# Layer 1's casts moved into layer 0's passes, and the attention driven by a table of rows

**Profiler page.** One profiled execution on the slowest core, in us unless ns is written; L12 is line 12 of the kernel. 1 busy time (PEld: TensorE's weight loads), 2 busy tenths in 40 slices (PEclk: granted clock), 3 DMA queues, 4 the chain that ended last, 5 costly groups with the idle time before them and its releaser, 6 DMA issues.

```text
span 2673.7 us, 40642 instructions; the slowest of 8 cores (2641.7 to 2673.7 us)
## 1 busy us (share of the span) xinstructions
PE 2515.3 (94%) x12704; PEld 1167.9 (44%) x12704; DVE 1463.3 (55%) x3409; ACT 880.7 (33%) x1230; POOL 1012.5 (38%) x686
## 2 busy tenths in 40 slices
PE   6889997889999999989999999899999999999998
PEld 2334443434444344434444444344444444444443
DVE  3144344434446575757567755465666667664443
ACT  3333233232112144235315522344235315422420
POOL 0122111111002576557457721220457557744432
PEclk9999998989999999999999999999999999999999
DMA  9399999932984655466535545863646535633432
GB/s 193 40 184 170 155 157 174 179 96 90 241 224 165 172 192 182 177 153 207 185 139 194 207 174 180 205 172 109 227 145 207 194 136 191 211 132 138 153 114 79
DMA packets 129586, 443.97 MB, mean 166 GB/s; under 512 B 11904, under 2 KB 18048, under 8 KB 129376
## 3 DMA queue, kind: packets, MB, share of 16 engines
q1 hardware_dynamic: 99648, 386.84, 42.6%
q0 software_dynamic: 29728, 54.53, 17.0%
HBM read 397.03 MB, written 134.48 MB: 199 GB/s over the span
## 4 chain that ended last, share of the span: by engine, by line
PE 78%; DMA 7%; DVE 7%; issue 4%; ACT 2%; POOL 1%; SPq 1%; DVEq 0%; ACTq 0%; another core or an unknown queue 0%; POOLq 0%
PE PS L490 28%; PE PS L573 23%; PE PS L525 11%; PE PS L389 3%; DMA A<-x_in 3%; PE PS L434 3%; PE PS L410 3%; PE PS L377 2%; PE PS L367 1%; DMA A<-xa 1%; PE PS L456 1%; DMA A<-s_gu 1%; DVE BNS L766 1%; DMA s_gu<-A 1%; DVE BNS L763 1%
## 5 line engine op out<-in xcount | busy, mean ns | idle before, releaser
L490 PE MATMUL PS<-A 128*128 128x512 bf16 x4032 | 888.2, 383 | 25.3 <-DVE A L990 12.2
L573 PE MATMUL PS<-A 128*128 128x512 bf16 x3072 | 670.1, 379 | 0.0
L490 PEld LDWEIGHTS PS<-A 128*128 128x128 bf16 x4032 | 395.4, 99 | 516.1 <-issue 55.4
L573 PEld LDWEIGHTS PS<-A 128*128 128x128 bf16 x3072 | 299.2, 98 | 355.9 <-issue 0.4
L1479 POOL TENSOR_TENSOR A<-A 128x1024 f32<-128x1024 f32 x64 | 150.4, 2351 | 524.3 <-DVE A L1026 524.3
L525 PE MATMUL PS<-A 128*128 128x512 bf16 x1536 | 340.7, 380 | 0.0
L1421 POOL TENSOR_TENSOR A<-A 128x512 bf16<-128x512 f32 x144 | 183.1, 1272 | 301.9 <-DVE A L952 301.9
L1150 ACT ACTIVATE A<-PS 128x512 bf16<-128x512 f32 (+5 forms) x246 | 174.1, 726 | 343.9 <-PE PS L377 129.9
L1410 POOL TENSOR_TENSOR A<-A 128x1024 f32<-128x1024 f32 x32 | 75.2, 2350 | 544.1 <-ACT A L1193 544.1
L525 PEld LDWEIGHTS PS<-A 128*128 128x128 bf16 x1536 | 147.8, 98 | 178.3 <-issue 7.6
L990 DVE SCALAR_TENSOR_TENSOR A<-PS,A 128x512 f32<-128x512 f32 x144 | 99.6, 691 | 195.3 <-PE PS L490 157.3
(11 more groups left out here) (121 smaller groups left out, 2613.1 us busy)
## 6 DMA issues: line engine op xcount, KB each, us to landing
A<-s_gu SPq DMA_DIRECT2D x144, 896.0 KB, 5.1
A<-x_in SPq DMA_DIRECT2D x64, 512.0 KB, 19.3
A<-xa SPq DMA_DIRECT2D x64, 512.0 KB, 6.2
A<-xc SPq DMA_DIRECT2D x64, 512.0 KB, 6.8
s_gu<-A SPq DMA_DIRECT2D x48, 640.0 KB, 5.1
s_gu<-gu POOLq DMA_DIRECT2D x48, 512.0 KB, 65.5
A<-s_gu SPq DMA_DIRECT2D x96, 256.0 KB, 5.9
xa<-A SPq DMA_DIRECT2D x32, 512.0 KB, 14.4
```

Of the source, the lines that this page charges most:

```text
L490: ins = pe.matmul(b, A[:, w + cc * 128:w + (cc + 1) * 128], A[:, x + cc * 512:x + (cc + 1) * 512], start=(fresh and cc == 0), stop=(cc == ...
L573: ins = pe.matmul(b, A[:, H0 + hc * 1024 + t * 128: H0 + hc * 1024 + (t + 1) * 128], A[:, WD0 + hc * 1024 + dh * 512: WD0 + hc * 1024 + (d ...
```

**Old kernel.**

- time, median of 3: 2684.06 us (2668.32 to 2838.52)
- the profiled execution, its span on the slowest core: 2673.7 us
- spans of the eight cores: 2641.7 to 2673.7 us
- PE busy: 2515.3 us, 94%
- DVE / ACT / POOL busy: 55% / 33% / 38%
- A<-x_in, 512 KB, issue to landing, median: 19.3 us
- s_gu<-gu (a cast), issue to landing, median: 65.5 us
- A<-s_gu, 896 KB, issue to landing, median: 5.1 us

**Task.**

```python
for layer in (0, 1):
    x = x + layernorm(attn(layernorm(x)))   # layer 0: causal softmax attention, layer 1: windowed
    x = x + layernorm(ffn(layernorm(x)))    # silu(x @ wg.T) * (x @ wu.T) @ wd.T
# layer 0 attention
q, k, v = x @ Wq.T, x @ Wk.T, x @ Wv.T
out = softmax(where(causal, q @ k.T / 32, -inf)) @ v
# FFN weights are int32, dequantised by 1/127; x is [16, 2048, 1024], hidden 3072
```

**Change tried.** Layer 1's casts (24 halves of 256 rows of `gu`, and five matrices in four pieces each) leave the attention; of the halves, eight were issued at the end of passes 0 and 1 before. All 44 pieces are now issued one by one in the down products of passes 0 to 2 and the groups of passes 1 to 3. The attention's x tiles, values, queries and statistics follow tables by row, and XS0 has eight places. WQ0 moves to make room.

```diff
@@ -38,6 +38,20 @@
          5: [11, 12, 13, 14, 15, 24, 25], 6: [26, 27, 28, 29, 30, 31]}
 TAIL_PASS = 4
 
+X_ROWS = {0: (8, 9), 1: (10, 11), 2: (12, 13), 3: (14, 15), 4: (16,), 5: (17,), 6: (18,), 7: (19,),
+          16: (20, 21), 17: (22, 23), 18: (24, 25), 19: (26,), 20: (27,), 21: (28,), 22: (29,), 23: (30,), 24: (31,),
+          27: (32, 33), 28: (34, 35), 29: (36, 37), 30: (38, 39)}
+V_ROWS = {1: (8, 9), 2: (10, 11), 3: (12, 13), 4: (14, 15), 5: (16,), 6: (17,), 7: (18,), 8: (19,),
+          17: (20, 21), 18: (22, 23), 19: (24, 25), 20: (26,), 21: (27,), 22: (28,), 23: (29,), 24: (30,), 25: (31,)}
+G_ROWS = {n: (n // 4 + 1, (2 * (n % 4), 2 * (n % 4) + 1)) for n in range(16)}
+G_ROWS.update({18: (5, (0, 1, 2, 3)), 19: (5, (4, 5, 6, 7)), 21: (6, (0, 1, 2)), 22: (6, (3, 4, 5)), 23: (6, (6, 7)),
+               25: (7, (0, 1, 2)), 26: (7, (3, 4, 5)), 27: (7, (6, 7))})
+S_ROWS = {0: (16, 17), 1: (18, 19), 2: (20, 21), 3: (22, 23), 4: (24,), 5: (25,), 6: (26,), 7: (27,),
+          16: (28, 29), 17: (30, 31), 26: (32, 33), 27: (34, 35), 28: (36, 37), 29: (38, 39)}
+
+CAST_DOWN = {B: (0, 1, 2, 3, 4, 5) for B in (0, 1, 2)}
+CAST_GROUPS = {1: (3, 5, 8, 10, 13, 15, 18, 20, 22), 2: (3, 5, 8, 10, 13, 15, 18, 20, 22),
+               3: (3, 6, 9, 11, 13, 15, 18, 21)}
 
 DOWN = {B: (7, 0, 1, 2, 3, 4, 5, 6) if B == 3 else tuple(range(8)) for B in range(8)}
 
@@ -118,7 +132,7 @@
 
         def GT0(g):
             return kb(40 + 8 * (g % 2))
-        M0, WV0, WQ0, WK0 = kb(96), kb(112), kb(188), kb(40)
+        M0, WV0, WQ0, WK0 = kb(96), kb(112), kb(128), kb(40)
 
         def P0(n):
             return kb(128 + 4 * (n % 2))
@@ -133,6 +147,8 @@
             return f32(160 + 4 * (t % 4))
 
         def XS0(u):
+            if u < 32:
+                return kb(188 + 2 * (u % 8))
             if u < 40:
                 return kb(176 + 2 * (u % 2))
             return (kb(176), kb(178), kb(158), kb(204))[u % 4]
@@ -464,19 +480,14 @@
                     if n:
                         p_tiles(n - 1)
                     scores(n)
-                    if 4 <= n < 28:
-                        x_tile(n + 4)
-                    if 27 <= n < 31:
-                        x_tile(32 + 2 * (n - 27))
-                        x_tile(33 + 2 * (n - 27))
+                    for t in X_ROWS.get(n, ()):
+                        x_tile(t)
                     if n:
                         weighted(n - 1)
-                    if 5 <= n < 29:
-                        values(n + 3)
-                    if n < 4:
-                        queries(1, range(2 * n, 2 * n + 2))
-                    elif n % 4 == 3 and n < 31:
-                        queries(n // 4 + 1, range(8))
+                    for t in V_ROWS.get(n, ()):
+                        values(t)
+                    if n in G_ROWS:
+                        queries(*G_ROWS[n])
                 p_tiles(31)
                 weighted(31)
 
@@ -854,10 +865,10 @@
 
             def attention():
                 dv.wait_ge(S["consts"], 32)
-                for u in range(0, 8, 2):
+                for u in range(0, 16, 2):
                     x_stats((u, u + 1))
                     normal([("x", u), ("x", u + 1)], 1)
-                    if u % 4 == 2:
+                    if u in (2, 6):
                         for t in range(u - 2, u + 2):
                             x_evac(t)
                 for n in range(33):
@@ -872,12 +883,9 @@
                         nk = 128 * (n % 16 + 1)
                         dv.wait_ge(S["s_ps"], n + 1)
                         dv.reduce_max(NM[:, n % 2:n % 2 + 1], PS[:, 0:nk], axis=AX.X, negate=True).then_inc(S["negmax"], 1)
-                    if 4 <= n < 28:
-                        x_evac(n + 4)
-                    if 27 <= n < 31:
-                        x_evac(32 + 2 * (n - 27))
-                        x_evac(33 + 2 * (n - 27))
-                    us = (n + 6,) if 2 <= n < 26 else (32 + 2 * (n - 26), 33 + 2 * (n - 26)) if 26 <= n < 30 else ()
+                    for t in X_ROWS.get(n, ()):
+                        x_evac(t)
+                    us = S_ROWS.get(n, ())
                     if us:
                         x_stats(us)
                     if n:
@@ -1139,7 +1147,9 @@
 
                 cnt, rs, nb = R[("x", u)]
                 ac.wait_ge(S["nb"], cnt)
-                if 2 <= u < 40:
+                if 8 <= u < 32:
+                    wait_fill(ac, ("X", u - 8))
+                elif 34 <= u < 40:
                     wait_fill(ac, ("X", u - 2))
                 elif u >= 44:
                     wait_fill(ac, ("X", u - 4))
@@ -1176,15 +1186,20 @@
                         b = wait_fill(ac, ("M", cc, hf))
                         copy(("M", cc, hf), A[:, M0 + cc * 1024 + hf * 512: M0 + cc * 1024 + (hf + 1) * 512], bank(b),
                              scale=QK_SCALE)
-                queries(0, range(8))
+                        if hf == 1 and cc % 2:
+                            normalise(8 + cc // 2)
+                for dc in range(8):
+                    queries(0, (dc,))
+                    if dc % 2:
+                        normalise(12 + dc // 2)
                 for n in range(33):
                     if n < 32:
                         nk = 128 * (n % 16 + 1)
                         ac.wait_ge(S["negmax"], n + 1)
                         ac.activation(out=A[:, P0(n):P0(n) + nk], in_=PS[:, 0:nk], func=AF.Exp, bias=NM[:, n % 2:n % 2 + 1],
                                       accum_out=LS[:, n % 2:n % 2 + 1]).then_inc(S["exp"], 1)
-                    if 5 <= n < 29:
-                        values(n + 3)
+                    for t in V_ROWS.get(n, ()):
+                        values(t)
                     if n:
                         cnt, rs, nb = R[("o", n - 1)]
                         ac.wait_ge(S["nb"], cnt)
@@ -1192,13 +1207,10 @@
                             ac.wait_ge(S["xadd"], n - 2)
                         ac.activation(out=Y(n - 1), in_=PS[:, 2048:3072], func=AF.Identity, scale=rs, bias=nb
                                       ).then_inc(S["o_apply"], 1)
-                    us = (n + 6,) if 2 <= n < 26 else (32 + 2 * (n - 26), 33 + 2 * (n - 26)) if 26 <= n < 30 else ()
-                    for u in us:
+                    for u in S_ROWS.get(n, ()):
                         normalise(u)
-                    if n < 4:
-                        queries(1, range(2 * n, 2 * n + 2))
-                    elif n % 4 == 3 and n < 31:
-                        queries(n // 4 + 1, range(8))
+                    if n in G_ROWS:
+                        queries(*G_ROWS[n])
 
             def x_evac(u):
                 b = wait_fill(ac, ("X", u))
@@ -1369,11 +1381,18 @@
 
 
         def gpsimd_program(po):
-            def cast_raw(l, i):
-                for to in (0, 3584):
-                    of = to and 1024
-                    po.dma_start(out=s_gu[l][i * 256:(i + 1) * 256, to:to + 1024],
-                                 in_=gu[l][i * 256:(i + 1) * 256, of:of + 1024]).then_inc(S["wraw%d" % l], 16)
+            def cast_half(l, i, h):
+                to, of = ((0, 0), (3584, 1024))[h]
+                po.dma_start(out=s_gu[l][i * 256:(i + 1) * 256, to:to + 1024],
+                             in_=gu[l][i * 256:(i + 1) * 256, of:of + 1024]).then_inc(S["wraw%d" % l], 16)
+
+            def cast_piece(p):
+                if p < 24:
+                    cast_half(1, p // 2, p % 2)
+                else:
+                    w, r = divmod(p - 24, 4)
+                    po.dma_start(out=s_l1w[w][r * 256:(r + 1) * 256, :], in_=l1w[w][r * 256:(r + 1) * 256, :],
+                                 max_dma_last_dim=4096).then_inc(S["cast_w"], 16)
 
             def input_sums(B, p):
 
@@ -1398,13 +1417,8 @@
                     po.dma_start(out=A[:, dst:dst + 8192].rearrange("p (c d) -> p c d", d=1024)[:, :, lo:hi],
                                  in_=src.rearrange("(c p) d -> p c d", p=128)[:, :, lo:hi]).then_inc(S[sem], 16)
                 for n in range(32):
-                    if n < 24 and n % 2 == 0:
-                        cast_raw(0, n // 2)
-                    if n % 5 == 3 and n < 25:
-                        po.dma_start(out=s_l1w[n // 5][:, :], in_=l1w[n // 5][:, :], max_dma_last_dim=4096
-                                     ).then_inc(S["cast_w"], 16)
-                    if n < 16 and n % 2:
-                        cast_raw(1, n // 2)
+                    if n < 24:
+                        cast_half(0, n // 2, n % 2)
                     po.wait_ge(S["xr_in%d" % (n % 4)], 16 * (n // 4 + 1))
                     po.wait_ge(S["o_apply"], n + 1)
                     po.tensor_tensor(out=XR(n), in0=Y(n), in1=XR(n), op=ALU.add).then_inc(S["xadd"], 1)
@@ -1468,6 +1482,8 @@
                     if g:
                         hidden(B, g - 1)
                     chain_gamma(B, g)
+                    if g in CAST_GROUPS.get(B, ()):
+                        cast_piece(next(pieces))
 
```

(16 more changed lines are left out.)

**Estimate beforehand.** The prediction took TensorE to bound the kernel, starved in the attention where the change acts. From 2684 us it took 50 us of attention gains and added 6 us net for casts beside weight loads: 2640 us, range 2605 to 2678.

**After the run.** Slower: a run takes 1.1% more time than it did.

The changed kernel took 2698.69 and 2703.67 us, against 2668 to 2684 us for the kernel before: the ratio is 1.0108, 95% interval 1.0072 to 1.0143. The profiled execution took 2698.69 us, with a span of 2696.9 us.

The account below looks back on a forecast made before the run.

Parts of the forecast that it names:

- 50 us won in the attention: Attention: 30 of 37.4 us and 12 of 18.5 us of TensorE waits back, plus about 8 of 10 us of clock.
- 6 us lost in passes 1 to 3: Passes: 44 single pieces beside the weight loads cost 15 us, less 8.8 us from vanished pairs, net 6 us.
- At an estimated 0.35 us each they cost 15 us: Passes' weight loads: estimated cost of the 44 single cast pieces running beside them, before taking off 8.8 us.
- The prediction's strongest way to a slower kernel: Passes: single pieces hold weight loads back like pairs, 2.2 us each, 97 us for 44; 2722 us total; slower given 0.08.
- its 8.8 us: Pass starts before: L490 waited twice behind two cast pieces issued back to back, 8.8 us, read as 4.4 us a pair.
- the starvation: Attention, 100 to 640 us: TensorE idles 62.4 us in all before value products, weighted sums and L434.
- 30 of the 37.4 us: Attention: the part of TensorE's 37.4 us idle time before the value products expected back.
- 12 of the 18.5 us back: Attention: the part of TensorE's 18.5 us idle time, placed before the weighted sums, expected back.
- about 8 of 10 us lost to a low granted clock: Attention stretches with full DMA engines: clock at 0.83 and 0.90 costs 10 us, of which about 8 return.
- No gain from 200 to 250 us: Attention, 200 to 250 us: TensorE is busy 48.33 of 50 us at full clock, so nothing is won.

**Why the prediction was wrong.**

The prediction was 2640 us: 50 us won in the attention, 6 us lost in passes 1 to 3. On the slowest cores 12 us were won and 36 us lost (5 and 31 on the mean of the eight cores), and the kernel got slower by 1.1%. Two steps failed, the cost of the casts (30 us more than forecast) and the gain of the attention (38 us less).

**The main cause: what a cast costs beside the weight loads.** The change puts 26 cast pieces into the groups of passes 1 to 3, where TensorE's products need freshly loaded weights, and 18 into the down products. The step that failed is the price put on them: "At an estimated 0.35 us each they cost 15 us". The 0.35 had no row behind it. With the 26 pieces that stand in the groups of passes 1 to 3 issued in the attention instead, those passes took 785.6 us instead of 836.5, and the kernel took 0.9932 of the time before instead of 1.0108. That is 51 us for 26 pieces, 2.0 us each on the slowest cores (44 us, 1.7 us each, on the mean of the eight). These passes load 896 KB of weights for every group, three groups deep. In this stretch the loads took a median of 7.4 us from issue to landing with the pieces (at most 18.6), against 4.8 us before (at most 13.1), and TensorE waited for them 14 times, 36.2 us in all, against 8.8. The landing times of these loads, issue to landing, before and after:

```profile
DMA to landing us min/median/max: 4.5/4.8/13.1
DMA to landing us min/median/max: 4.4/7.4/18.6
```

One such moment in the changed kernel, on TensorE and then in the queue that issues the loads:

```profile
1030.82 12.25 PE L501 MATMUL PS<-A 128*128 128x512 bf16 x56 [2.14 <-DMA A<-s_gu]
1052.19 4.42 PE L501 MATMUL PS<-A 128*128 128x512 bf16 x10 [9.12 <-DMA A<-s_gu]
```

```profile
1026.64 2.80 SPq L1643 DMA_DIRECT2D A<-xa  x4
1034.52 0.32 SPq L1569 DMA_DIRECT2D A<-s_gu  x1
```

The load issued at 1034.52 landed 17.4 us later, behind four input tiles and beside casts that GpSimd had issued at 1030.29 and 1043.92, and TensorE idled 9.12 us for it. By the Trainium skill, DMA: Bandwidth & Descriptors, section "Issuing engines are not separate DMA queues", transfers started by sync or GpSimd run on the same 16 DMA engines and interleave. The traces agree: beside the casts issued on GpSimd the loads issued on sync took 7.4 us at the median, and 5.0 us with those 26 pieces issued in the attention.

It is the bytes and, for the most part, not the issuing. With 26 casts of a sixteenth of the bytes in the same places, and the real pieces in the attention, the passes took 791.5 us, 6 us more than without any. With the same bytes in quarters they took 826.7 us: the wait for weights fell to 21.0 us, but TensorE's wait for VectorE rose from 7.5 to 15.7 us beside four times as many issues, so whether the size of one cast or the average load weighs more stays open. The Trainium skill, DMA: Bandwidth & Descriptors, says in "Queues, rings and completion order" that a DMA engine goes round robin between the queues it has work for, a packet at a time; no run here shows that turn-taking itself. Whether the load is felt most in the DMA engines or in the memory of eight cores that all cast at once was not tried.

**How the other side was priced.** The prediction's strongest way to a slower kernel was that each piece costs 2.2 us, 2722 us in all. Its mechanism was the right one and its price per piece near the measured 2.0. It was too high for the passes, 88 us net where 36 us were lost, because it charged all 44 pieces: the 18 in the down products cost nothing that shows (with only those left in the passes, TensorE waited 1.2 us for weight pieces). The price came by a misreading, though, so its nearness is partly luck. The kernel before issued four pieces at each of two pass ends, not two, so its 8.8 us were 1.1 us a piece in waits. The 26 pieces in the groups cost 1.4 us each in waits (36.2 / 26), and the rest is mostly clock. The prediction had a price from a row for its rival and put a sixth of it, without a row, into its own sum.

**The attention: right about the starvation, wrong that nothing takes its place.** The forecast gave back 30 of the 37.4 us that TensorE waited before the value products. The changed kernel has 5.7 us left there, so 32 came back. With the casts moved and the old order of the attention kept, the attention ended at 611 us instead of 651, 40 us of the 50 forecast, by lighter DMA traffic alone. Part of both sizes is the core they were read on: on the mean of the eight cores the wait had been 29.0 us, and the attention ended 29 us earlier. The step that failed is that a second wait, of 18.5 us, would shrink too, "12 of the 18.5 us back". It was also misnamed: it stands before the transposes of the probabilities, not before the weighted sums. It rose to 37.3 us. The change puts query units, mostly two, into 24 of the 32 rows, right ahead of the transposes, and ScalarE copies them out of PSUM only after the previous row's norm. With those copies put ahead of the norm the wait fell to 4.7 us, the attention ended at 589 us instead of 639, and the kernel took 0.9912 of the time before. The copies' place is the only thing that was changed for it. The order was in the diff: the prediction looked at what a row gains and not at what stands between a product and the bank it fills.

**The clock.** The forecast that about 8 of 10 us lost to a low granted clock return held between 400 and 500 us, where the granted clock went from 0.83 and 0.90 to 1.00. But it fell where the new waits came, to 0.93 from 250 to 300 us (with the copies first it was 1.00 from 200 to 300 us), so over the attention, from 100 us to its end, it rose only from 0.94 to 0.96.

**No gain from 200 to 250 us**, where TensorE had been busy almost all the time, was right, but it became a loss: TensorE is busy 45.97 of those 50 us after, against 48.33 before.

**What to carry to other kernels.**

Background traffic is moved to where the foreground has slack, and a low mean DMA share does not show slack: passes with a share of 0.60 lost 51 us to 26 pieces, an attention at 0.44 took the same pieces and ended no later, and down products took 18. Price a background transfer by what the same kind did in the stage that is to receive it, per piece, and count the pieces of that row.

When work is spread finer between dependent steps, follow who empties each bank and what stands ahead of that in the emptying engine's order. Here ScalarE waited 5 us in a row to apply a norm, while the query units behind it in its order became ready to copy; two lines moved were worth 1.9%.

**What the runs showed that was not expected.**

A short wait costs more than itself. In the attention 32.6 us more of short waits (18 of them, at most 6.0 us long) came with 16.4 us more busy time for nearly the same matmuls (483.4 against 467.0 us, granted clock 0.96 against 0.99). In the passes, with and without the 26 pieces, 35.0 us of waits came with 13.5 us more busy time. So each microsecond of TensorE's waiting came with another 0.4 to 0.5 of slower work.

With the casts where they had been, the table of rows with its eight places for normalised tiles ended the attention 9 us earlier (632.5 against 641.3 us, mean of the six cores at the usual clock and of the same six before). With the casts moved away it was worth something only with the copies first: the attention then ended at 589 us, against 639 us with the copies last, and against 611 us with two places and the old order under the same casts. The old order with its own copies put first was not tried, so how much of those 22 us is the table's is not shown.

Each half of the change cured the starvation before the value products without the other: 7.6 us were left there with the casts moved and the old order, and 5.7 us, on the six cores at the usual clock, with the table and the casts where they had been. So their gains could not add up.
